# Causal mask matmuls over half the columns, and hidden-layer blocks ordered behind the turned choice, in a one-core transformer block

## The chip, the cores and the metric

One core of one Trainium2 chip runs the whole program. The metric is device microseconds of one execution. The engines are named as in the profile: PE (TensorE matmuls), PEld (its weight loads), DVE (VectorE), ACT (ScalarE), POOL (GpSimd) and SP (the queue that issues all DMAs here).

## The reference, cut to what matters

A block over x of 4 batches x 1024 tokens x 256, with 16 heads of 16, and a top-4-of-16 blockwise feed-forward layer; both branches read the same normalised x:

```python
xn = _layernorm(x)
# attention
q, k, v = heads(xn @ Wq.T + bq), heads(xn @ Wk.T + bk), heads(xn @ Wv.T + bv)
q, k = rope(q), rope(k)
att = softmax(where(tril, q @ k.T / sqrt(16), -inf))
a = merge(att @ v) @ Wo.T + bo
# routed feed-forward, 16 blocks of 64 hidden units
mask = top_k(softmax(xn @ router_w.T + router_b), 4)
h = relu(where(mask, xn @ w1.T + b1, 0))
out = x + a + (where(mask, h, 0) @ w2.T + b2)
```

## The kernel before

**Groups and units.** The work is 16 groups: 4 batches of 4 groups, four heads each. For each group the kernel first forms all scores once to get each query's maximum, then forms the transposed scores again with the negated maximum folded in as two extra rows, exponentiates them and multiplies by the values:

- `max_unit` (L1307 and L1316): scores with queries on partitions, 12 units per group (`MAXU`, widths 512, 384, 256 and 128 keys). DVE reduces each bank to a maximum (L1580).
- `score` (L1362 and L1371): scores with keys on partitions, 12 units per group. ACT takes the exponential of each bank into `probs` (L1118).
- `pv` (L1385): `probs` times the values into `o_bank`; DVE normalises the result (L1612 to L1619).

Two heads run side by side in two strips of 64 rows of the array (`tile_position` row 0 and 64), each strip into its own bank. Units wider than 256 columns put one head in a bank and come in two parts; units of 256 or 128 columns put two heads in a bank (`each` is 2).

**The mask.** A unit on the diagonal gets the causal mask by accumulating a 128x128 square of 0 and -1e30 onto its bank. The square is contracted in two steps of 64 rows, so each such unit or part issues four bf16 matmuls: two steps in two strips. In `max_unit` the identity half is the stationary operand and the triangle half moves (L1316); in `score` the triangle half is stationary and the identity half moves (L1371). Of the identity half of a step, only 64 of the 128 columns are not zero. In a two-head bank each matmul moves 2x128 columns, in a one-head bank 128. Eight of the twelve units of each kind in a group carry a mask: four are one-head units in two parts, four (widths 256 and 128, both halves) are two-head units.

**The dense work.** Between those units PE is given the fp32 work of the feed-forward layer and the projections, as "twins" in the same two strips (L1233): `hid2` (first layer, blocks of w1 in pairs; 2 parts of 8 recorded matmuls), `ffn2` (second layer), `proj2`, `v2` (values and router logits) and `out2` (output projection of the batch before, which reads `rope_sb`, filled from `y_scratch` by DMA). In batches 1 to 3, POOL multiplies the hidden values by gates (L1006), which SP loads back from `gate_scratch`, where the turned choice (`chosenT`: PE transposes at L1205, a DVE copy, a store by SP) was put.

**The order.** All engines run one order that a planner, `arrange()`, writes when the program is made. It keeps a clock in columns of PE (2.4 of them are a nanosecond), with guesses for when banks are read and POOL's chains are done, and emits maxima, scores, `pv` runs, dense work and DVE chores one by one. `group_work(b, g)` lists the dense work of each group with the unit from which it may come; `pull()` brings feed-forward work (`ffn2`, `hid2`) or a `proj2` forward from later groups when a group's list has run dry. PE, DVE, ACT and POOL each follow that order through semaphores; nothing is reordered when the program runs. In the planner a mask costs

```python
masks = 0 if i > 3 and c == 0 else 2 * P
for at in fill_pair(what, (w + masks) * each // PAIR):
```

that is 256 columns for a one-head pair of banks and 512 for a two-head pair.

SP's queue is written out by hand. At the start of a batch after the first it issues, in this order: the maxima of the group, the query and key stacks of the group after next, `store_chosen`, `store_y` of the last half group of the batch before, `load_y` of it, then four loads of gates.

Of the kernel before, what the change touches and what calls it, by code (L numbers as in the profile page):

```python
# [9 lines left out]
BF16 = mybir.dt.bfloat16  # L10
# [64 lines left out]
AHEAD = NU * GH + 8  # L75
SWITCH, SWAP = 480, 600
V_LEAD, S_LEAD = 2000, 2000
# [91 lines left out]
def after(k, works):  # L169

    return [(k, what) for what in works]


def group_work(b, g):
# [3 lines left out]
    if g == 0:  # L178
        if b:
            w += after(0, [("chosenT", b)] + hid2(b, 0, 0)) + after(4, out2(b - 1, 0, 2))  # L180
            w += after(5, hid2(b, 0, 2, 4)) + after(7, out2(b - 1, 4, 6) + hid2(b, 0, 6))
        else:
            w += after(0, hid2(b, 2, 0, 2, 4, 6) + ffn2(b, 4))
# [86 lines left out]
def arrange():  # L270
# [68 lines left out]
    def do_max():  # L339
        nonlocal maxed, heads  # L340
        what = maxima[maxed]
        n, k = what[1:3]
        i, c, w = MAXU[k]
        order.append(what)
        maxed += 1
        each = GH // MAX_PARTS[k]
        heads += each
        masks = 0 if i > 3 and c == 0 else 2 * P
        for at in fill_pair(what, (w + masks) * each // PAIR):
            read(what, at, each // PAIR * 5 * w // 2 + 190)  # L350
        if k in (3, NU - 1) and what[3] == MAX_PARTS[k] - 1:
            order.append(("maxT", n, k // 4 and 1))
            ready["vector"] += CHORE["maxT"]
            placed[n, k // 4 and 1] = ready["vector"] + PLACE

    def do_score():
# [5 lines left out]
        scored += each  # L362
        columns = each // PAIR * (width(k) + (2 * P if diagonal(*UNITS[k]) else 0))
        for at in fill_pair(what, columns):
# [30 lines left out]
    def work_ready(what):  # L395
        kind, b = what[0], what[1:2] != () and what[1]
        if kind in TWIN_PARTS and what[-1] >= TWIN_PARTS[kind] // 2:
            return swapped[what[:-1]] <= clock
        if kind == "ffn2" and b:
            t, part = what[2:]  # L400
# [200 lines left out]
def block_kernel(nc, x, wqT, bq, wkT, bk, wvT, bv, woT, bo, rwT, rb, w1T, b1, w2T, b2,  # L601
                 cos_c, sin_c, ident_c, identb_c, tri_halves_c, eye_halves_c, sel_c, wo_last_c, term_scratch, max_scratch, y_scratch, gate_scratch, out):
    with ExitStack() as ctx:
# [26 lines left out]
        identb = sb("identb", [P, P], BF16)  # L630
        tri_halves = sb("tri_halves", [P, 2, P], BF16)
        eye_halves = sb("eye_halves", [P, 2, P], BF16)
        gates = sb("gates", [P, 2, FB, QTR], BF16)
# [91 lines left out]
        def _(sp):  # L725
# [19 lines left out]
            sp.dma_start(sel, sel_c).then_inc(mask_in, 16)  # L745
            sp.dma_start(tri_halves[:], tri_halves_c).then_inc(mask_in, 16)
            sp.dma_start(eye_halves[:], eye_halves_c).then_inc(mask_in, 16)
            sp.dma_start(w1_sb[:], w1T.rearrange("(k p) n -> p k n", p=P)).then_inc(w1_in, 16)
# [411 lines left out]
        def _(pe):  # L1160
# [124 lines left out]
            def out_twin(b, t, part):  # L1285
# [6 lines left out]
                if part == 1:  # L1292
                    last.then_inc(m_fill, 2)

            def max_unit(n, k, p):

# [13 lines left out]
                if mask:  # L1310
                    squares = [bank[:, 0:each * w].rearrange("p (d w) -> p d w", w=w)[:, :, w - P:] for bank in pair]
                    for step in range(2):
                        for s in range(PAIR):
                            rows = slice(s * STRIP, (s + 1) * STRIP)
                            square = tri_halves[rows, step, None, :].broadcast_to([STRIP, each, P])
                            last = nc.tensor.matmul(squares[s], eye_halves[rows, step, :], square, start=False, stop=(step == 1),  # L1316
                                                    tile_position=(s * STRIP, 0))
                last.then_inc(m_fill, PAIR)
# [29 lines left out]
            def score(n, k, p):  # L1348
# [16 lines left out]
                if mask:  # L1365
                    squares = [bank[:, 0:each * w].rearrange("p (d w) -> p d w", w=w)[:, :, 0:P] for bank in pair]
                    for step in range(2):
                        for s in range(PAIR):
                            rows = slice(s * STRIP, (s + 1) * STRIP)
                            eye = eye_halves[rows, step, None, :].broadcast_to([STRIP, each, P])  # L1370
                            last = nc.tensor.matmul(squares[s], tri_halves[rows, step, :], eye, start=False,  # L1371
                                                    stop=(step == 1), tile_position=(s * STRIP, 0))
                last.then_inc(s_fill, PAIR)
# [45 lines left out]
            for what in FIRST:  # L1419
# [4 lines left out]
                if what == ("chosenT", 0):  # L1424
                    pe.wait_ge(mask_in, 64)
                if what == ("hid", 0, 0, 0):
# [22 lines left out]
        def _(dve):  # L1449
# [244 lines left out]
            turn_halves(0, 3)  # L1694
            dve.wait_ge(mask_in, 64)
            for what in STEPS:
# [20 lines left out]
def constants():  # L1717
# [17 lines left out]
    def strips(square):  # L1735
# [3 lines left out]
    return {"cos": cos, "sin": sin, "ident": eye, "identb": eye.astype(bf),   # L1739
            "tri_halves": strips(tri[:, HALF - P:]).astype(bf), "eye_halves": strips(eye).astype(bf),  # L1740
            "sel": sel.astype(bf)}
# [32 lines left out]
```

## Time and profile before

| what | value |
|---|---|
| three timed runs | 798.91, 801.75, 803.65 us (median 801.75) |
| the profiled execution | 798.72 us, span 796.9 us |
| mean granted TensorE clock | 0.989 of full |
| busy share of the span | PE 95%, DVE 71%, ACT 52%, POOL 32% |

The profiled execution's own time is 1.8 us more than the span from its first to its last instruction. The trace's times count from the first instruction. A PE row's start and duration overlap with its neighbours', because matmuls are pipelined; what a group of matmuls costs is read from where the next group's matmuls begin and end.

### The profile page before, as it was taken

The page shows a single profiled execution, that of the slowest core. Times are in us where ns is not written, and L with a number is a line of the kernel's source. Part 1 is how long each engine was busy: PE and PEld are TensorE (multiplying, and loading weights), DVE is VectorE, ACT ScalarE, POOL GpSimd, SP SyncE. Part 2 cuts the span into 40 slices and gives each one's busy share as a digit, 9 for nine tenths or more (in the row PEclk, how much of TensorE's full clock was granted, in tenths as well). Part 3 has the DMA queues.
Part 4 walks back from the last instruction along what each step waited for, and adds up shares of the span by engine and source line. Part 5 has one row for each costly group of instructions (what it writes and reads, how often), then busy time and mean ns, then how long its engine had stood idle before and what let it go on. Part 6 is the DMA issues. An engine that isn't in the chain of part 4 may idle for free.

```text
span 796.9 us, 18882 instructions
## 1 busy us (share of the span) xinstructions
PE 758.0 (95%) x7467; PEld 507.4 (64%) x7467; DVE 564.1 (71%) x1235; ACT 410.6 (52%) x890; POOL 256.6 (32%) x159
## 2 busy tenths in 40 slices
PE   7989999999989699999999999999999999999998
PEld 3678865555646456666677665756676665677675
DVE  6758858787778568677687777868567677777322
ACT  4404455655563554545455545554656555555573
POOL 3290133664000166751506031935602022011110
PEclk9999999999999799999999999999999999999999
DMA  7982706452251746317071664434254363510012
GB/s 255 300 172 83 175 2 148 172 101 95 61 170 27 153 160 146 151 40 178 5 169 61 118 166 93 128 122 96 81 97 135 67 139 98 135 36 24 5 55 80
DMA packets 60038, 89.66 MB, mean 113 GB/s; under 512 B 13312, under 2 KB 40576, under 8 KB 59952
## 3 DMA queue, kind: packets, MB, share of 16 engines
q1 hardware_dynamic: 59952, 88.46, 42.4%
q8 instruction: 61, 1.00, 0.6%
q14 instruction: 25, 0.20, 0.1%
HBM read 49.81 MB, written 38.63 MB: 111 GB/s over the span
## 4 chain that ended last, share of the span: by engine, by line
PE 85%; DVE 6%; ACT 4%; DMA 2%; issue 2%; SPq 0%; ACTq 0%; DVEq 0%
PE banks L1233 37%; PE o_bank L1385 16%; PE banks L1362 10%; PE banks L1307 9%; PE banks L1371 4%; PE banks L1316 3%; ACT probs L1118 2%; PE banks L1187 2%; DVE row_max L1580 2%; DVE part_max L1580 1%; DMA y_scratch<-o_norm 1%; PE banks L1196 1%; PE banks L1213 1%; ACT hT L1104 1%; DVE max_pcT L1593 1%
## 5 line engine op out<-in xcount | busy, mean ns | idle before, releaser
L1118 ACT ACTIVATE probs<-banks 128x512 f32<-128x512 f32 (+2 forms) x640 | 316.6, 555 | 290.8 <-PE banks L1371 191.0
L1580 DVE TENSOR_REDUCE row_max<-banks 128x1 f32<-128x384 f32 (+3 forms) x384 | 210.4, 596 | 102.0 <-PE banks L1316 101.4
L1580 DVE TENSOR_REDUCE part_max<-banks 128x1 f32<-128x512 f32 x256 | 160.7, 682 | 39.2 <-PE banks L1307 38.1
L1307 PE MATMUL banks<-k_st,q_st 48*128 48x512 f32 (+3 forms) x768 | 175.1, 465 | 8.9 <-issue 2.5
L1362 PE MATMUL banks<-q_st,k_st 50*128 50x512 f32 (+3 forms) x768 | 160.1, 429 | 9.7 <-ACT probs L1118 4.5
L1006 POOL TENSOR_TENSOR hT<-hT,gates 128x512 f32<-128x512 f32 x48 | 55.4, 1159 | 332.8 <-ACT hT L1104 181.7
L1233 PE MATMUL banks<-w_sb,hT 64*128 64x256 f32 x1024 | 139.6, 387 | 0.0
L1385 PE MATMUL o_bank<-probs,v_sb 128*17 128x512 f32 (+3 forms) x1536 | 133.4, 487 | 2.2 <-DVE o_norm L1619 1.1
L1233 PE MATMUL banks<-xnT,w_sb 64*128 64x256 f32 x960 | 129.3, 389 | 3.5 <-ACT hT L1104 1.6
L1307 PEld LDWEIGHTS banks<-k_st,q_st 48*128 48x128 f32 x768 | 79.6, 187 | 54.2 <-issue 27.4
L1233 PEld LDWEIGHTS banks<-xnT,w_sb 64*128 64x128 f32 x960 | 90.7, 186 | 19.7 <-DVE part_max L1580 4.3
L1233 PEld LDWEIGHTS banks<-w_sb,hT 64*128 64x128 f32 x1024 | 99.5, 189 | 5.6 <-issue 0.5
L1362 PEld LDWEIGHTS banks<-q_st,k_st 50*128 50x128 f32 x768 | 76.6, 186 | 39.7 <-issue 13.3
L1385 PEld LDWEIGHTS o_bank<-probs,v_sb 128*17 128x17 f32 x1536 | 40.4, 97 | 86.7 <-issue 60.4
L1104 ACT ACTIVATE hT<-banks,b_sb 128x256 f32<-128x256 f32 x128 | 54.1, 473 | 59.9 <-PE banks L1233 33.2
L1316 PE MATMUL banks<-tri_halves,eye_halves 64*128 64x128 bf16 (+1 forms) x768 | 66.2, 241 | 0.0
L1371 PE MATMUL banks<-eye_halves,tri_halves 64*128 64x128 bf16 (+1 forms) x768 | 65.6, 241 | 0.0
L976 POOL TENSOR_TENSOR rope_sb<-rope_sb,sin_sb 128x1024 f32<-128x1024 f32 x14 | 33.1, 2364 | 92.8 <-DVE rope_sb L1523 92.8
L1612 DVE STREAM_TRANSPOSE o_bank<-o_bank 128x512 f32<-128x512 f32 x31 | 22.6, 729 | 43.6 <-PE o_bank L1385 43.5
L1316 PEld LDWEIGHTS banks<-tri_halves,eye_halves 64*128 64x128 bf16 x768 | 26.1, 96 | 23.6 <-issue 16.3
L1013 POOL TENSOR_SCALAR x_sb<-x_sb,mv,rstd 128x256 f32<-128x256 f32 x24 | 29.1, 1224 | 34.6 <-DVE rstd L1501 34.6
L1233 PE MATMUL banks<-wo_sb,rope_sb 64*128 64x256 f32 x224 | 32.3, 408 | 5.6 <-DMA rope_sb<-y_scratch 5.2
(104 smaller groups left out, 640.5 us busy)
## 6 DMA issues: line engine op xcount, KB each, us to landing
term_scratch<-highs SPq DMA_DIRECT2D x28, 512.0 KB, 3.6
q_st<-term_scratch SPq DMA_DIRECT2D x32, 384.0 KB, 6.3
k_st<-term_scratch SPq DMA_DIRECT2D x32, 384.0 KB, 9.7
y_scratch<-o_norm SPq DMA_DIRECT2D x31, 256.0 KB, 2.9
term_scratch<-rope_sb SPq DMA_DIRECT2D x14, 512.0 KB, 4.4
gates<-gate_scratch SPq DMA_DIRECT2D x24, 256.0 KB, 6.1
acc<-in_x SPq DMA_DIRECT2D x8, 512.0 KB, 3.9
rope_sb<-y_scratch SPq DMA_DIRECT2D x15, 256.0 KB
```

The source lines that it names most:

```text
L976: nc.gpsimd.tensor_tensor(y2, y2, sin_sb[:], ALU.mult).then_inc(rotated, 1)
L1006: nc.gpsimd.tensor_tensor(hT[:, blocks, :], hT[:, blocks, :], gates[:, q % 2, blocks, :], ALU.mult).then_inc(gated, 1)
L1013: nc.gpsimd.tensor_scalar(x_sb[:, t, :], x_sb[:, t, :], mv[:, t, 0:1], rstd[:, t:t + 1], ALU.subtract, ALU.mult).then_inc(xn_ready, 1)
L1104: nc.scalar.activation(hT[:, m, :], filled("hid", b, q, m)[:, 0:QTR], ACT.Relu, bias=b1_sb[:, m:m + 1]).then_inc(s_out, 1)
L1118: nc.scalar.activation(to, heads, ACT.Exp, scale=SCALE).then_inc(s_out, 1)
L1233: last = nc.tensor.matmul(tiles[i][:, 0:moving.shape[-1]], lhsT(rows, k, i), moving, start=not second and k == 0, stop=second and k == las ...
L1307: last = nc.tensor.matmul(pair[s][:, d * w:(d + 1) * w], q_st[rows, at, p * each + d, i * P:(i + 1) * P], k_st[rows, at, p * each + d, c * ...
L1316: last = nc.tensor.matmul(squares[s], eye_halves[rows, step, :], square, start=False, stop=(step == 1), tile_position=(s * STRIP, 0))
L1362: last = nc.tensor.matmul(pair[s][:, d * w:(d + 1) * w], k_st[rows, at, p * each + d, j * P:(j + 1) * P], q_st[rows, at, p * each + d, q0: ...
L1371: last = nc.tensor.matmul(squares[s], tri_halves[rows, step, :], eye, start=False, stop=(step == 1), tile_position=(s * STRIP, 0))
L1385: last = nc.tensor.matmul(o_bank[h * OW:h * OW + VW, q0:HALF], v_sb[:, b % 2, j, g * GH + h, :], probs[:, h, PROBS_AT[u]:PROBS_AT[u] + HAL ...
L1580: nc.vector.tensor_reduce(to, bank, AX.X, ALU.max).then_inc(m_out, 1)
```

## The change

Four edits.

1. `mask_squares` takes the place of both mask loops. The identity half is always the moving operand; in a two-head bank each step moves only the 64 columns of its own half for both heads (2x64 instead of 2x128), in a one-head bank all 128 as before. `max_unit` therefore needs the transposed triangle, `tri_back`, as its stationary operand.
2. `tri_back` is one more constant of 64 KB: one more DMA at the start, before `eye_halves`, and the waits on `mask_in` count 80 instead of 64.
3. The planner costs a mask at 430 columns for either kind of bank.
4. `hid2` of batches 1 to 3 may not be placed before the batch's `chosenT` has been (`gates` is set when it is), and in the first group of a batch `out2` of tiles 0 and 2 comes behind the `hid2` blocks 2 and 4.

```diff
-SWITCH, SWAP = 480, 600
+SWITCH, SWAP, MASK = 480, 600, 430
...
-            w += after(0, [("chosenT", b)] + hid2(b, 0, 0)) + after(4, out2(b - 1, 0, 2))
-            w += after(5, hid2(b, 0, 2, 4)) + after(7, out2(b - 1, 4, 6) + hid2(b, 0, 6))
+            w += after(0, [("chosenT", b)] + hid2(b, 0, 0)) + after(5, hid2(b, 0, 2, 4))
+            w += after(5, out2(b - 1, 0, 2)) + after(7, out2(b - 1, 4, 6) + hid2(b, 0, 6))
...
-        masks = 0 if i > 3 and c == 0 else 2 * P
-        for at in fill_pair(what, (w + masks) * each // PAIR):
+        masks = 0 if i > 3 and c == 0 else MASK
+        for at in fill_pair(what, w * each // PAIR + masks):
...
-        columns = each // PAIR * (width(k) + (2 * P if diagonal(*UNITS[k]) else 0))
+        columns = each // PAIR * width(k) + (MASK if diagonal(*UNITS[k]) else 0)
...
+        if kind == "hid2" and b and b not in gates:
+            return False
...
             sp.dma_start(tri_halves[:], tri_halves_c).then_inc(mask_in, 16)
+            sp.dma_start(tri_back[:], tri_back_c).then_inc(mask_in, 16)
...
+            def mask_squares(squares, table):
+
+                each = squares[0].shape[1]
+                for step in range(2):
+                    columns = slice(0, P) if each == 1 else slice(step * STRIP, (step + 1) * STRIP)
+                    for s in range(PAIR):
+                        rows = slice(s * STRIP, (s + 1) * STRIP)
+                        eye = eye_halves[rows, step, None, columns]
+                        last = nc.tensor.matmul(squares[s][:, :, columns], table[rows, step, :],
+                                                eye.broadcast_to([STRIP, each, columns.stop - columns.start]), start=False,
+                                                stop=(step == 1), tile_position=(s * STRIP, 0))
+                return last
...
-                    squares = [bank[:, 0:each * w].rearrange("p (d w) -> p d w", w=w)[:, :, w - P:] for bank in pair]
-                    for step in range(2):
-                        for s in range(PAIR):
-                            rows = slice(s * STRIP, (s + 1) * STRIP)
-                            square = tri_halves[rows, step, None, :].broadcast_to([STRIP, each, P])
-                            last = nc.tensor.matmul(squares[s], eye_halves[rows, step, :], square, start=False, stop=(step == 1),
-                                                    tile_position=(s * STRIP, 0))
+                    last = mask_squares([bank[:, 0:each * w].rearrange("p (d w) -> p d w", w=w)[:, :, w - P:] for bank in pair], tri_back)
...
-                    squares = [bank[:, 0:each * w].rearrange("p (d w) -> p d w", w=w)[:, :, 0:P] for bank in pair]
-                    for step in range(2):
-                        for s in range(PAIR):
-                            rows = slice(s * STRIP, (s + 1) * STRIP)
-                            eye = eye_halves[rows, step, None, :].broadcast_to([STRIP, each, P])
-                            last = nc.tensor.matmul(squares[s], tri_halves[rows, step, :], eye, start=False,
-                                                    stop=(step == 1), tile_position=(s * STRIP, 0))
+                    last = mask_squares([bank[:, 0:each * w].rearrange("p (d w) -> p d w", w=w)[:, :, 0:P] for bank in pair], tri_halves)
...
-                    pe.wait_ge(mask_in, 64)
+                    pe.wait_ge(mask_in, 80)
```

## Rows read from the trace of the kernel before

**Rows 1.** The page, part 1: busy us (share of span) and instructions.

```profile
PE 758.0 (95%) x7467; PEld 507.4 (64%) x7467; DVE 564.1 (71%) x1235; ACT 410.6 (52%) x890; POOL 256.6 (32%) x159
```

**Rows 2.** Windows: start:end, length, busy us by engine, then granted clock, DMA share, GB/s.

```profile
60.00:780.00 720.00, 690.94 (x7069) 461.77 (x7064) 517.58 (x1102) 385.42 (x832) 225.07 (x139) 0.99 0.40 103
193.00:208.00 15.00, 14.90 (x184) 10.25 (x180) 10.67 (x22) 8.83 (x20) 0.00 (x0) 1.00 0.02 3
208.00:250.00 42.00, 35.97 (x379) 20.86 (x380) 33.05 (x92) 26.11 (x65) 0.00 (x0) 1.00 0.42 110
265.80:276.00 10.20, 4.75 (x20) 3.30 (x22) 3.69 (x7) 3.50 (x8) 0.72 (x1) 0.50 0.61 143
```

**Rows 3.** Waits of the whole span: who for whom, us in total, times, longest.

```profile
ACT probs L1118 <- PE banks L1371: 191.0, 145, 5.8
POOL hT L1006 <- DMA gates<-gate_scratch: 151.1, 3, 87.6
DVE row_max L1580 <- PE banks L1316: 101.4, 113, 8.0
...
PE banks L1233 <- DMA rope_sb<-y_scratch: 5.2, 1, 5.2
```

**Rows 4.** Groups by line and shape, PE: count, busy us and mean ns.

```profile
L1371 PE MATMUL banks<-eye_halves,tri_halves 64*128 64x128 bf16 x512 | 39.0, 223 | 0.0
...
L1371 PE MATMUL banks<-eye_halves,tri_halves 64*128 64x256 bf16 x256 | 26.6, 275 | 0.0
```

**Rows 5.** Timeline of PE, two stretches: start, us, line, operation, count.

```profile
765.83 0.40 PE L1371 MATMUL banks<-eye_halves,tri_halves 64*128 64x256 bf16 x4
766.06 1.03 PE L1233 MATMUL banks<-w_sb,hT 64*128 64x256 f32 x8
...
782.19 0.30 PE L1371 MATMUL banks<-eye_halves,tri_halves 64*128 64x128 bf16 x4
782.31 1.09 PE L1233 MATMUL banks<-wo_sb,rope_sb 64*128 64x256 f32 x8
```

**Rows 6.** Timeline of the weight loads in the same two stretches.

```profile
765.83 0.12 PEld L1371 LDWEIGHTS banks<-eye_halves,tri_halves 64*128 64x128 bf16 x4
765.96 0.73 PEld L1233 LDWEIGHTS banks<-w_sb,hT 64*128 64x128 f32 x8
...
782.18 0.13 PEld L1371 LDWEIGHTS banks<-eye_halves,tri_halves 64*128 64x128 bf16 x4 [0.19 <-issue]
782.26 0.75 PEld L1233 LDWEIGHTS banks<-wo_sb,rope_sb 64*128 64x128 f32 x8
```

**Rows 7.** Timeline of PE around the start of batch 1; idle before in brackets.

```profile
195.16 1.13 PE L1233 MATMUL banks<-xnT,w_sb 64*128 64x256 f32 x8
...
204.72 1.09 PE L1233 MATMUL banks<-xnT,w_sb 64*128 64x256 f32 x8
...
251.42 0.61 PE L1205 MATMUL banks<-identb,chosen 128*16 128x128 bf16 x8
...
266.60 0.72 PE L1362 MATMUL banks<-q_st,k_st 50*128 50x512 f32 x2
272.53 2.08 PE L1233 MATMUL banks<-wo_sb,rope_sb 64*128 64x256 f32 x8 [5.22 <-DMA rope_sb<-y_scratch]
...
303.58 1.02 PE L1233 MATMUL banks<-w_sb,hT 64*128 64x256 f32 x7
```

**Rows 8.** Timeline of SP's DMA issues around the start of batch 1.

```profile
257.87 0.43 SPq L850 DMA_DIRECT2D gate_scratch<-chosenT  x1
258.35 0.41 SPq L872 DMA_DIRECT2D y_scratch<-o_norm  x1
267.87 0.62 SPq L883 DMA_DIRECT2D rope_sb<-y_scratch  x1
```

**Rows 9.** Waits of SP in the first 30 us.

```profile
SPq L778 <- ACT highs L1071: 3.8, 2, 2.9
```

**Rows 10.** Timeline of POOL, first multiplications by gates of batch 1.

```profile
287.15 2.28 POOL L1006 TENSOR_TENSOR hT<-hT,gates 128x512 f32<-128x512 f32 x2
```

More of the change, by code:

```diff
@@ L601, in block_kernel @@
 def block_kernel(nc, x, wqT, bq, wkT, bk, wvT, bv, woT, bo, rwT, rb, w1T, b1, w2T, b2,
-                 cos_c, sin_c, ident_c, identb_c, tri_halves_c, eye_halves_c, sel_c, wo_last_c, term_scratch, max_scratch, y_scratch, gate_scratch, out):
+                 cos_c, sin_c, ident_c, identb_c, tri_halves_c, tri_back_c, eye_halves_c, sel_c, wo_last_c, term_scratch, max_scratch, y_scratch, gate_scratch, out):
     with ExitStack() as ctx:
@@ L631, in block_kernel @@
         tri_halves = sb("tri_halves", [P, 2, P], BF16)
+        tri_back = sb("tri_back", [P, 2, P], BF16)
         eye_halves = sb("eye_halves", [P, 2, P], BF16)
@@ L1694, in _ @@
             turn_halves(0, 3)
-            dve.wait_ge(mask_in, 64)
+            dve.wait_ge(mask_in, 80)
             for what in STEPS:
@@ L1739, in constants @@
     return {"cos": cos, "sin": sin, "ident": eye, "identb": eye.astype(bf),
-            "tri_halves": strips(tri[:, HALF - P:]).astype(bf), "eye_halves": strips(eye).astype(bf),
+            "tri_halves": strips(tri[:, HALF - P:]).astype(bf), "tri_back": strips(tri[:, HALF - P:].T).astype(bf), "eye_halves": strips(eye).astype(bf),
             "sel": sel.astype(bf)}
```

## Prediction

> **What bounds the kernel now.** I read the page's busy shares first: PE is busy 95% of the span, DVE 71%, ACT 52% [rows 1]. A busy share can hide waits, so the windows come next: between 60 and 780 us, where start and end play no part, PE is busy 690.94 of 720 us, 29 us idle in all [rows 2]. Then the waits, to see who waits for whom where the masks lie: ACT waits 191.0 us for the mask matmuls of `score`, DVE 101.4 us for those of `max_unit` [rows 3]. So on the diagonal units the readers of the banks are waiting for PE, and time taken from a mask there is time taken from the path. Last the places where PE itself waits: one wait stands out, 5.2 us, once, for `rope_sb` from `y_scratch` [rows 3]; the timeline puts it at the start of batch 1, ahead of the `out2` that begins at 272.53 [rows 7].
>
> **Edit 1, the masks: which.** Four two-head units of each kind in each of 16 groups make 2 x 4 x 16 = 128 sets of four mask matmuls that change; the table by shape has 256 such matmuls in `score`, four to a set, so 64 sets, and `max_unit` as many [rows 4]. The one-head sets keep their 128 columns; that `max_unit` swaps stationary and moving operand costs nothing, because the table gives the two lines like times and the loads stay bf16 of 128 columns.
>
> **What one set costs.** After the change a two-head set moves 128 columns per matmul, as a one-head set does now, so the trace of before has the price. A two-head set keeps PE busy 26.6 / 64 = 0.416 us, a one-head set 39.0 / 128 = 0.305 us [rows 4]: 0.111 us less, which over 128 sets would be 14.2 us. But the set isn't alone. The next work on the same strips needs fp32 weights, and their loads start 0.13 us after the set's first load where the set has two heads, 0.08 us after it where it has one [rows 6]: the loads begin during the set's last step, so a longer step hides more of them. I therefore measure through the work behind: from the first mask matmul to the end of the next eight fp32 matmuls it is 766.06 + 1.03 - 765.83 = 1.26 us behind a two-head set and 782.31 + 1.09 - 782.19 = 1.21 us behind a one-head set [rows 5]. That is 0.05 us a set, 128 x 0.05 = 6.4 us. I take this end and not 0.111, since it is the whole sequence as the kernel runs it. Some of it PE will wait away for ACT or DVE; PE is idle 4% of the stretch [rows 2], so I give back 0.5 us and keep -5.9 us. Bounds: 0 (if two runs of 64 columns take as long as two of 128) and -14.2 us.
>
> A rule of the Trainium skill speaks for the larger end: TensorE: Matmul & The Clock Gate (Part 3, The mechanism) says that a weight load overlaps running matmuls only where its row group differs. By it the fp32 loads would wait for the mask's end in either kernel and the sum of this edit would be the full stream; the rows, where the loads start within the set, don't agree with it here. Another speaks against the edit: PSUM — Partial Sum Buffer (Specifications) says that any non-contiguous access slows matmuls significantly, and the new output is two separate runs of 64; by it the sum would be near 0, and no run here shows runs that short.
>
> **Edit 2, a constant more.** One DMA issue on SP takes about 0.43 us [rows 8]. SP later waits 3.8 us in two waits for ACT before it stores the first pieces [rows 9], so the issue is hidden: 0; uncovered it costs 0.4 us, more only by the 64 KB in the queues. I take 0, at most +0.5.
>
> **Edit 4, the hidden-layer blocks.** For batch 1 the order of before pulls `hid2` blocks 0 and 2 ahead of `chosenT`: four parts between 195.16 and 204.72, each of eight fp32 matmuls [rows 7]. Eight such matmuls add 1.26 - 0.416 = 0.84 us to a two-head set and 1.21 - 0.305 = 0.90 to a one-head set [rows 4, 5]; at 0.86 four parts are 3.4 us. They go behind `chosenT` at 251.42, and `out2` 0 and 2 come behind `hid2` 2 and 4. In batches 2 and 3 only block 0 moves, by a few steps, across no wait of PE: 0.
>
> Where they lay, 193 to 208, PE was busy 14.90 of 15 us, with DVE at 10.67 and ACT at 8.83 [rows 2]: taking 3.4 us out shortens that stretch, unless the one behind it, 208 to 250, where PE is already idle 6 of 42 us, lacks the filler. I give back 1.0 us for that. Where they go, PE has a hole: after the scores at 266.60 it waits 5.22 us for `y` [rows 7]. When `y` lands is not set by PE's dense work: SP stores the chosen at 257.87, then `o_norm` at 258.35, and can issue the load of `rope_sb` only at 267.87 [rows 8], all after `chosenT`. So the landing stays 21.1 us behind `chosenT` (272.53 - 251.42), and 3.4 us of work put in between shrinks the wait to about 1.8 us. Gain 3.4 - 1.0 = 2.4 us.
>
> That hole also cost clock: from 265.8 to 276.0 the granted clock was 0.50 of full [rows 2], the 1.2 of the two levels of 1.2 and 2.4 GHz. Of these 10.2 us 5.2 were the wait, and the other 5.0 us did 2.5 us of work: 2.5 us lost, as the `out2` part of 2.08 us for eight matmuls shows against 1.03 to 1.09 elsewhere [rows 5, 7]. With a short wait I expect the clock to stay up: -2.5. Edit 4 in sum: -4.9 us, bounds 0 (stall and clock stay) and -5.2 - 2.5 = -7.7 us.
>
> What is queued behind: the gates. POOL waited 151.1 us for gates in three waits, the longest 87.6 [rows 3], because two multiplications stood in its queue before their `chosenT`. In the whole list of waits PE waits for POOL nowhere, so ending that wait gives PE nothing: 0. The danger is the other way, that multiplications now come too late for `ffn2`; those of batch 1 ended at 287.15 + 2.28 = 289.43 [rows 10], PE's first `ffn2` began at 303.58 [rows 7], so 14 us are spare.
>
> **Edit 3, the planner's costs.** A one-head mask is costed at 430 instead of 256 columns, a two-head one at 430 instead of 512. Per group that is 16 x 174 - 8 x 82 = +2128 columns; at 2.4 columns a nanosecond 0.9 us, over 16 groups 14 us of the planner's clock. No instruction is added, but the order changes everywhere. What it can win is the rest of PE's idle time, 29.1 - 5.2 = 23.9 us; what it can lose is of the same kind. No row shows another order. I take 0 and plus or minus 5 us, a fifth of that.
>
> **The sum.** 798.7 (the profiled execution's own time) - 5.9 - 4.9 = 787.9 us. That execution lies 3.0 us below the median of the runs shown and 0.2 us below their lowest. I add half of that distance, 1.5, for a median of new runs: 789.4 us.
>
> **The rivals.**
>
> A. *The mask's whole stream is saved.* The loads behind a set are not exposed, and 128 x 0.111 = 14.2 us go: 789.4 - 8.3 = 781.1. For it: the difference in busy time [rows 4]. Against: the starts of the loads, and 0.05 us through the next eight matmuls [rows 5, 6]. It is what the Trainium skill's rule on loads (TensorE: Matmul & The Clock Gate) would give.
>
> B. *The order gives it back.* The masks save 5.9, but the stretch 208 to 250, already 14% idle, starves without the pulled blocks, the wait for `y` stays, and new waits for banks take the rest: 798.7 - 5.9 + 1.5 = 794.3, with up to 5 us from the new order 799.3. For it: in 208 to 250 PE is the one that is idle [rows 2]. Against: the work put behind `chosenT` can only cover the hole.
>
> C. *The change doesn't do what it says.* Runs of 64 are no cheaper: only edit 4 counts, 798.7 - 4.9 + 1.5 = 795.3. For it: no row has such runs. It is what the Trainium skill's rule on access patterns (PSUM — Partial Sum Buffer) would give. Against: two-head sets of width 256 write two separate runs now, and their 0.111 us above one-head sets is plain stream.
>
> D. *Slower: the gates come late.* All four multiplications of a batch's first quarter now follow `chosenT` and the load of gates, and on POOL they may stand behind normalisation and bias. Should `ffn2` reach PE before they end, PE stands in order, and the clock falls as at 265.8: a hole like that one costs 5.2 + 2.5 = 7.7 us. In one batch that gives 797 (789.4 + 7.7); in all three 789.4 + 23.1 = 812.5. It decides from the point where the multiplications end over 14 us later against `ffn2` than now, in at least two batches. Against: those 14 us, and that batches 2 and 3 already have most blocks behind `chosenT`.
>
> **How the numbers follow.** Chances: the forecast 0.58 (784 to 793), A 0.08, B 0.18, C 0.07, D 0.09. I predict 789.4 us, the likeliest case. The range is 780 to 798: down to A, up through C and most of B; that leaves out D and the tail of B, under 0.2. Half a per cent, 4 us, is about what a measurement of this kernel can tell from no change. Faster by more: the forecast 0.57, A 0.08, C 0.05, B 0.04 = 0.74; within: 0.01 + C 0.02 + B 0.13 + D 0.01 = 0.17; slower: D 0.08 and B 0.01 = 0.09.
>
> **What the new profile would show.** Two-head mask sets with PE busy 0.31 us instead of 0.416; from a set's start through eight fp32 matmuls 1.21, not 1.26. No PE wait of 5 us for `rope_sb` at the start of batch 1, a granted clock of 1.00 there, and POOL's longest wait for gates far under 87.6 us. PE idle between 60 and its end at or below 24 us. Wrong would be: a new PE wait of microseconds, above all for hidden values that POOL multiplies, a stretch of half clock elsewhere, or two-head sets that stay at 0.41 us.

## The result and the profile after

The changed kernel took 831.92 us (median; 829.48 to 834.29), the kernel before 801.62 us beside it: a ratio of 1.0376 (95% interval 1.0343 to 1.0409), 30 us slower where 12 us faster was forecast. The profiled execution took 830.22 us, its span 828.4 us.

The page of the kernel after: its span, the busy shares (against [rows 1]), the granted clock in 40 slices, and the two groups of mask matmuls.

```profile
span 828.4 us, 18881 instructions
...
PE 772.9 (93%) x7467; PEld 513.4 (62%) x7467; DVE 569.9 (69%) x1235; ACT 412.2 (50%) x890; POOL 256.7 (31%) x159
...
PEclk9999999999979699999999999999999998699999
...
L1307 PE MATMUL banks<-eye_halves,tri_back 64*128 64x128 bf16 x768 | 60.9, 226 | 0.0
L1307 PE MATMUL banks<-eye_halves,tri_halves 64*128 64x128 bf16 x768 | 59.9, 225 | 0.0
```

The masks did what the diff says: all 1536 move 128 columns, and the 66.2 + 65.6 us that the two lines were busy before are 120.8. Yet PE is busy 14.9 us longer in all, at a lower clock, and idle 828.4 - 772.9 = 55.5 us instead of 796.9 - 758.0 = 38.9. A small ledger keeps these apart: idle is span less PE's busy time; the clock's part is the span times what the granted clock lacks of full; the rest is work at full clock. It is rough, because idle time at half clock stands in both of the first two.

| kernel | idle | clock's part | rest | span |
|---|---|---|---|---|
| before (clock 0.989) | 38.9 | 8.8 | 749.2 | 796.9 |
| after (clock 0.963) | 55.5 | 30.7 | 742.2 | 828.4 |
| difference | +16.6 | +21.9 | -7.0 | +31.5 |

The masks' gain is in the rest. What was lost, 38.5 us, is idle time and clock. Where, the windows of the kernel after say (columns as in [rows 2]): four stretches of the whole span, then 60 to 811 us, and the pieces with a low clock at the two places that are read below.

```profile
0.00:218.00 218.00, 200.98 (x1773) 134.19 (x1773) 161.30 (x362) 103.10 (x226) 84.79 (x49) 0.98 0.50 138
218.00:367.00 149.00, 133.67 (x1247) 82.84 (x1246) 105.56 (x240) 71.80 (x150) 46.05 (x29) 0.90 0.45 117
367.00:686.00 319.00, 309.97 (x3220) 210.33 (x3221) 233.69 (x503) 173.66 (x381) 106.14 (x67) 0.99 0.41 107
686.00:828.40 142.40, 128.31 (x1236) 86.02 (x1228) 69.35 (x134) 63.66 (x134) 19.71 (x15) 0.93 0.20 57
60.00:811.00 751.00, 706.42 (x7079) 468.01 (x7074) 521.92 (x1100) 390.37 (x840) 225.12 (x139) 0.96 0.37 99
267.50:277.80 10.30, 9.03 (x46) 6.26 (x46) 8.45 (x18) 3.23 (x6) 0.00 (x0) 0.50 0.83 143
284.60:291.50 6.90, 5.71 (x26) 3.67 (x30) 2.04 (x4) 1.70 (x4) 2.43 (x3) 0.51 0.89 191
694.20:701.00 6.80, 4.42 (x28) 3.29 (x28) 1.68 (x4) 2.05 (x5) 0.29 (x1) 0.50 0.02 5
704.40:711.30 6.90, 4.88 (x20) 1.67 (x24) 5.75 (x7) 3.66 (x8) 2.11 (x1) 0.51 0.78 195
718.10:725.00 6.90, 6.90 (x55) 3.55 (x58) 3.87 (x6) 3.35 (x8) 0.00 (x0) 0.51 0.02 5
```

Two stretches of the kernel before, to set against the second and the last of these:

```profile
215.00:359.00 144.00, 129.92 (x1266) 81.40 (x1262) 103.94 (x232) 71.23 (x154) 54.55 (x33) 0.95 0.46 124
679.00:796.90 117.90, 114.61 (x1190) 80.62 (x1190) 62.02 (x126) 63.02 (x132) 13.92 (x12) 1.00 0.20 55
```

Of +31.5 us, 24.5 lie in the last stretch (142.4 against 117.9), 5 at the start of batch 1 and 3 ahead of it; the long middle is 1 us shorter. The last stretches do not hold quite the same work, 1236 matmuls against 1190: in the ledger the 24.5 us are 14.1 - 3.3 = 10.8 of idle time, some 10 of clock (142.4 x 0.07) and some 4 of work that the new order has left for the end. In both losing stretches the clock falls, to 0.50 in pieces, the lower of its two levels of 1.2 and 2.4 GHz. The last of those pieces, 718.1 to 725.0, has PE busy all of its 6.9 us.

The waits of the kernel after, PE's own longest and POOL's for gates (against [rows 3]):

```profile
PE banks L1373 <- DMA q_st<-max_scratch: 7.6, 1, 7.6
PE banks L1373 <- ACT probs L1122: 6.5, 15, 0.8
PE banks L1373 <- DVE part_max L1585: 5.0, 7, 1.9
PE banks L1237 <- DMA rope_sb<-y_scratch: 4.9, 1, 4.9
...
POOL hT L1010 <- DMA gates<-gate_scratch: 74.0, 2, 48.2
```

POOL's longest wait for gates fell from 87.6 to 48.2 us, and PE waits for POOL nowhere. But PE's wait for `y` stayed (4.9 against 5.2), and a new one of 7.6 us stands at the last batch, for the rows of maxima. Both are waits for a DMA; the timelines show why these were issued late. First PE in the kernel after (columns as in [rows 7]):

```profile
242.31 1.02 PE L1209 MATMUL banks<-identb,chosen 128*16 128x128 bf16 x8
...
285.79 2.08 PE L1237 MATMUL banks<-wo_sb,rope_sb 64*128 64x256 f32 x8 [4.94 <-DMA rope_sb<-y_scratch]
...
696.58 0.80 PE L1373 MATMUL banks<-q_st,k_st 50*128 50x512 f32 x2 [7.58 <-DMA q_st<-max_scratch]
```

SP's issues around these two places (against [rows 8]):

```profile
265.60 1.09 SPq L839 DMA_DIRECT2D max_scratch<-max_pcT  x2
268.75 1.22 SPq L801 DMA_DIRECT2D q_st<-term_scratch  x2
270.02 0.90 SPq L801 DMA_DIRECT2D k_st<-term_scratch  x2
270.96 0.43 SPq L854 DMA_DIRECT2D gate_scratch<-chosenT  x1
271.44 0.41 SPq L876 DMA_DIRECT2D y_scratch<-o_norm  x1
280.91 0.63 SPq L887 DMA_DIRECT2D rope_sb<-y_scratch  x1
...
686.47 0.38 SPq L776 DMA_DIRECT2D out<-acc  x1
689.41 0.37 SPq L765 DMA_DIRECT2D acc<-in_x  x1
690.43 1.07 SPq L839 DMA_DIRECT2D max_scratch<-max_pcT  x2
694.73 0.57 SPq L845 DMA_DIRECT2D q_st<-max_scratch  x2
```

And on DVE, when what SP stores was ready:

```profile
249.56 0.72 DVE L1624 STREAM_TRANSPOSE o_norm<-o_bank 128x512 f32<-128x512 f32 x1
265.38 0.19 DVE L1599 SCALAR_TENSOR_TENSOR max_pcT<-max_turn,max_pcT 128x32 f32<-128x32 f32 x1
...
681.80 0.19 DVE L1599 SCALAR_TENSOR_TENSOR max_pcT<-max_turn,max_pcT 128x32 f32<-128x32 f32 x1
```

In the kernel before, the same maxima of batch 1:

```profile
252.71 0.19 DVE L1594 SCALAR_TENSOR_TENSOR max_pcT<-max_turn,max_pcT 128x32 f32<-128x32 f32 x1
```

*Batch 1.* The chosen were turned by 244, and `o_norm` was ready at 250.28, but SP stored neither before 270.96. It stood at the instruction ahead of them, the store of the group's maxima, and these came off DVE only at 265.57. In the order of before they stood a few steps ahead of `chosenT`; in the new one they came off DVE 23 us behind the turn of the chosen at 242.31. So `y` landed 43.5 us behind that turn instead of 21.1. Counted from the maxima the two landings are alike: 285.79 - 265.57 = 20.2 us, and 272.53 - 252.90 = 19.6 before.

*Batch 3.* The maxima were ready at 681.99, and SP issued their store at 690.43, 8.4 us later: ahead of it in the hand-written queue stand the store of `acc` for the second half of the batch before (686.47, when DVE's last sums after `out2` were done) and the reload (689.41, when that store had landed). PE reached that group's scores and waited 7.58 us.

The Trainium skill (DMA: Bandwidth & Descriptors, Anatomy of one DMA — SWDGE (gpsimd) path) notes, beside its account of transfers that GpSimd issues, that DMA engines wait on no semaphore: any such wait happens on the issuing sequencer ahead of the dispatch. The trace agrees for SP: what stood behind the waiting store on SP was late, with the data lying ready for 21.2 and 8.4 us.

### The profile page after: what moved, and what is told of

The parts are those of the page before. It is cut to its first block, busy times and chain, and to the rows that moved or that the text cites. A ratio compares the mean times of both kernels' runs of the same rounds, so it can differ in the third digit from the quotient of the medians.

```text
span 828.4 us, 18881 instructions
## 1 busy us (share of the span) xinstructions
PE 772.9 (93%) x7467; PEld 513.4 (62%) x7467; DVE 569.9 (69%) x1235; ACT 412.2 (50%) x890; POOL 256.7 (31%) x159
## 4 chain that ended last, share of the span: by engine, by line
PE 83%; DVE 8%; ACT 4%; DMA 3%; issue 2%; SPq 0%; ACTq 0%; DVEq 0%
PE banks L1237 36%; PE o_bank L1390 16%; PE banks L1373 11%; PE banks L1324 9%; PE banks L1307 5%; ACT probs L1122 3%; DVE row_max L1585 2%; PE banks L1191 2%; DVE max_pcT L1599 1%; DVE part_max L1585 1%; DMA y_scratch<-o_norm 1%; PE banks L1200 1%; PE banks L1217 1%; PE banks L1181 1%; DVE max_pcT L1598 1%
## 5 line engine op out<-in xcount | busy, mean ns | idle before, releaser
L1324 PE MATMUL banks<-k_st,q_st 48*128 48x512 f32 (+3 forms) x768 | 181.0, 478 | 10.6 <-DVE part_max L1585 2.9
L1373 PE MATMUL banks<-q_st,k_st 50*128 50x512 f32 (+3 forms) x768 | 163.6, 438 | 22.6 <-DMA q_st<-max_scratch 7.6
L1390 PE MATMUL o_bank<-probs,v_sb 128*17 128x512 f32 (+3 forms) x1536 | 138.7, 503 | 0.0
L1237 PE MATMUL banks<-xnT,w_sb 64*128 64x256 f32 x960 | 131.5, 392 | 1.2 <-DVE part_max L1585 0.5
L1324 PEld LDWEIGHTS banks<-k_st,q_st 48*128 48x128 f32 x768 | 81.3, 192 | 55.4 <-issue 23.7
L1373 PEld LDWEIGHTS banks<-q_st,k_st 50*128 50x128 f32 x768 | 79.1, 193 | 55.2 <-issue 16.7
L1237 PEld LDWEIGHTS banks<-xnT,w_sb 64*128 64x128 f32 x960 | 91.7, 189 | 13.6 <-PE banks L1237 2.5
L1307 PE MATMUL banks<-eye_halves,tri_back 64*128 64x128 bf16 x768 | 60.9, 226 | 0.0
L1307 PE MATMUL banks<-eye_halves,tri_halves 64*128 64x128 bf16 x768 | 59.9, 225 | 0.0
L1307 PEld LDWEIGHTS banks<-eye_halves,tri_back 64*128 64x128 bf16 x768 | 27.0, 98 | 23.6 <-issue 17.5
```

The costliest lines, as they stand in the source:

```text
L1237: last = nc.tensor.matmul(tiles[i][:, 0:moving.shape[-1]], lhsT(rows, k, i), moving, start=not second and k == 0, stop=second and k == las ...
L1307: last = nc.tensor.matmul(squares[s][:, :, columns], table[rows, step, :], eye.broadcast_to([STRIP, each, columns.stop - columns.start]), ...
L1324: last = nc.tensor.matmul(pair[s][:, d * w:(d + 1) * w], q_st[rows, at, p * each + d, i * P:(i + 1) * P], k_st[rows, at, p * each + d, c * ...
L1373: last = nc.tensor.matmul(pair[s][:, d * w:(d + 1) * w], k_st[rows, at, p * each + d, j * P:(j + 1) * P], q_st[rows, at, p * each + d, q0: ...
L1390: last = nc.tensor.matmul(o_bank[h * OW:h * OW + VW, q0:HALF], v_sb[:, b % 2, j, g * GH + h, :], probs[:, h, PROBS_AT[u]:PROBS_AT[u] + HAL ...
```

## The experiments

Names below: the new masks (edits 1 and 2), the new costs (edit 3), the rule that `hid2` follows `chosenT` and the later place of `out2` (both edit 4). Ratios are against the kernel before, run beside it.

### Each edit by itself

**e1: new masks, the planner and so the order of before.** The diff's `mask_squares` and `tri_back`, nothing else.

> Only the narrow masks and the constant they need; the planner and so the order of all engines are those of the kernel before. Theory (the masks pay, the new order costs): 4 to 7 us faster than before, ratio 0.991 to 0.995, two-head mask sets at 0.31 us of PE time, and granted clock as before. Rival (the narrow masks themselves cost: short runs, or less activity and so a lower clock): not faster, ratio 1.00 to 1.02, with half-clock stretches that the kernel before does not have.

Measured: 797.56 us, 0.9948 (0.9929 to 0.9967), 4.2 us faster. The timeline of PE, a two-head set and the eight fp32 matmuls behind it (against [rows 5]):

```profile
762.31 0.29 PE L1305 MATMUL banks<-eye_halves,tri_halves 64*128 64x128 bf16 x4
762.43 1.08 PE L1235 MATMUL banks<-w_sb,hT 64*128 64x256 f32 x8
```

From the first to the end it is 762.43 + 1.08 - 762.31 = 1.20 us, against 1.26 before. In the ledger the rest falls by 7.1, while idle time rises by 3.1 and the clock's part by 1.5. e1 and e15 have one order on PE and differ by 2.3 in the rest, so one execution gives it to a few us; over all runs it is 749.2 to 751.1 in the four kernels with the old masks (before, e2, e3, e4) and 739.2 to 744.9 in the fourteen with the new ones.

**e2: new costs alone**, with the masks of before (in `score` the like).

```diff
-        masks = 0 if i > 3 and c == 0 else 2 * P
-        for at in fill_pair(what, (w + masks) * each // PAIR):
+        masks = 0 if i > 3 and c == 0 else 430
+        for at in fill_pair(what, w * each // PAIR + masks):
```

> Only the planner's cost of a mask is 430 for either kind of bank; masks and the list of dense work as before. Theory a (the slower order comes from the blocks held behind the turned choice): within 5 us of before, ratio 0.994 to 1.006. Theory b (it comes from the costs): 15 to 36 us slower, ratio 1.02 to 1.045.

Measured: 816.95 us, 1.021 (1.0172 to 1.0249). No instruction differs from before, only the order: idle 45.7, clock's part 18.7, rest 750.1.

**e3: edit 4 alone**, with the masks and costs of before.

```diff
+        if kind == "hid2" and b and b not in gates:
+            return False
```

(and the two lines of `group_work` as in the change)

> Only the hidden-layer blocks held behind the turned choice and out2 placed behind blocks 2 and 4; masks and costs as before. Theory a (these make the order slow, because the stores of the batch before come later and the maxima's rows stand behind them on SP): 15 to 36 us slower, ratio 1.02 to 1.045, with a PE wait of several us for rows of maxima. Theory b (the costs do it): within 5 us of before.

Measured: 809.58 us, 1.0125 (1.0087 to 1.0162), between the two theories. No wait for the rows of maxima stands in the trace, and the wait for `y` is shorter than before (3.1 against 5.2):

```profile
PE banks L1235 <- DMA rope_sb<-y_scratch: 3.1, 1, 3.1
```

```profile
208.00:250.00 42.00, 36.88 (x332) 21.28 (x330) 30.65 (x97) 20.83 (x51) 9.66 (x8) 0.88 0.40 109
```

Much of what e3 loses lies in the stretch that now lacks the pulled blocks: from 220.2 to 239.0 us PE is given no dense work between scores and `pv`, and 208 to 250 us ran at a clock of 0.88, where before it was 1.00 [rows 2]. By an estimate from these two values that is 42 x 0.12 = 5.0 us; in the ledger of the whole execution the clock's part is 15.3 against 8.8 and idle time 40.3 against 38.9. `y` landed at 276.32, 37.3 us behind the turn of the chosen (239.01) and 19.6 behind the maxima (256.71).

**e4: edits 3 and 4, masks of before**: the order of the changed kernel without its gain.

> The whole order of the changed kernel, with the wide masks of before. If order and masks add up: the changed kernel's 832 us plus the 4 to 7 us that the masks save, 836 to 839, ratio 1.043 to 1.047. If the narrow masks are the cause of the loss: near before, ratio 0.99 to 1.01.

Measured: 835.96 us, 1.0437 (1.0415 to 1.0459). So the new order costs 35 us, and the masks take off 0.6% in it as they take off 0.5% in the old one. The two edits that change only the order do more harm together (+4.4%) than their sum (2.1 + 1.3).

### A bad draw, or a kind of order

A small change of a cost can move many steps of the order, so one slow order could be chance. **e5, e6**: e1 with a one-head mask costed at 262 or 266 instead of 256. **e11, e12**: the changed kernel with 425 or 435 instead of 430. (In `score` the like.)

```diff
-        masks = 0 if i > 3 and c == 0 else 2 * P
+        masks = 0 if i > 3 and c == 0 else 262
```

> The narrow masks with the planner as before, but its cost of a mask nudged from 256 to 262 columns per head, a change of 2% that says nothing true of the chip. Theory (the order of before is one good draw, and any other order that the planner writes is a worse one): 5 to 20 us slower than the narrow masks alone in the order of before (797.6), so 802 to 818, ratio to before 1.00 to 1.02. Rival (the loss belongs to the cost of 430 and to the moved blocks, not to change as such): 795 to 800, ratio 0.992 to 0.998.

> The same with 266 in place of 256, 4% off, a second draw. Theory (any other order is worse): 802 to 818, and not the same time as with 262. Rival (only the true edits lose): 795 to 800.

> The changed kernel with 425 in place of 430 for every mask set, a nudge of 1%. If the edits make every order slow: 825 to 838, as the changed kernel. If its 832 us is one bad draw among orders: over 6 us from it, 805 to 826, ratio 1.005 to 1.03.

> The same with 435, a second draw. If the edits make every order slow: 825 to 838. If 832 us is a bad draw: 805 to 826, and not the time of 425.

Measured: e5 800.12 us, 0.9992 (0.9964 to 1.002); e6 799.31 us, 0.9987 (0.9959 to 1.0014); e11 831.51 us, 1.0362 (1.0309 to 1.0415); e12 830.31 us, 1.036 (1.0299 to 1.042). These are fewer draws than four. Of the 1350 steps that `arrange()` writes, e5 has 844 at another place than e1, and e6 has the order of e5, with other banks; e11 has 209 at another place than the changed kernel, and e12 has the changed kernel's own order, with other banks. So one other order of the old kind costs 2 to 4 us against e1, and one near neighbour of the new order is as slow as it. That speaks for a loss that belongs to this kind of order, and e2, e3 and e9 are slower orders too, but so few do not rule out chance.

### Which part of edits 3 and 4

**e8: e1 and the rule alone**, `out2` where it was.

> Narrow masks, and of the order's edits only the rule that no hidden-layer block is placed before the turned choice; out2 stays from unit 4, ahead of blocks 2 and 4, and the costs are those of before. If the moved out2 does the harm of that edit: near the narrow masks alone, 796 to 801, ratio 0.993 to 0.999. If the rule itself starves the stretch before the choice: 803 to 812, ratio 1.002 to 1.013, with more idle and half clock between 190 and 260 us.

Measured: 801.91 us, 1.0017 (0.9988 to 1.0046): some 4 us over e1, between the two cases expected. In the ledger the clock's part is higher (16.7 against 10.3) and idle time lower (38.5 against 42.0).

**e9: e1, one-head masks costed at 430, two-head ones at 512 as before. e10: e1, one-head 256, two-head 430.**

```diff
+        masks = 0 if i > 3 and c == 0 else (430 if each == PAIR else 512)
+        for at in fill_pair(what, w * each // PAIR + masks):
```

> Narrow masks in the list of before; only the planner's cost of a one-head mask set is 430 columns, a two-head set stays at 512. Theory (dearer one-head sets make the planner's clock run ahead of the readers', and that spoils the order): most of the loss of the costs edit, 808 to 818, ratio 1.01 to 1.022. Rival (a draw like any other): 798 to 804, ratio 0.995 to 1.004.

> Narrow masks in the list of before; only the cost of a two-head mask set is 430, a one-head set stays at 256. Theory (the one-head costs do the harm): 796 to 804, ratio 0.994 to 1.003. Rival (the two-head costs do it): 808 to 818.

Measured: e9 818.38 us, 1.0167 (1.0085 to 1.0249); e10 800.38 us, 0.9976 (0.9945 to 1.0007). The dearer one-head mask costs some 20 us against e1 (e9's four runs lie between 809.90 and 823.29); the cheaper two-head mask is within what a nudge does. e9 has the two waits of the changed kernel without edit 4, so with `out2` where it was:

```profile
PE banks L1371 <- DMA q_st<-max_scratch: 5.1, 1, 5.1
...
PE banks L1235 <- DMA rope_sb<-y_scratch: 4.8, 1, 4.8
```

### The two waits on SP's queue

These change no engine's order but SP's: what was ready goes ahead of what waits. **e7**: the changed kernel, with the rows of maxima of the group after the batch's first ahead of the store of `acc`. **e13**: the changed kernel, in batch 1 with `y` ahead of the maxima. **e14**: both. **e15**: e1 with e13's edit. **e16**: e9 with both.

```diff
 e7, for b > 0, ahead of store_out(b - 1, 1) instead of behind load_acc(b, 1)
+                    place_maxima(n + 1, 1)
 e13, ahead of place_maxima(n, 1); behind store_chosen(b) these two only for b > 1
+                if b == 1:
+                    store_y(n - 1, 1)
+                    load_y(b - 1, 1, 2, 4)
```

> The changed kernel, but SP issues the second maxima of the second group of batches 1 to 3 before it waits to store the second half of the batch before, not after. Theory (with out2 moved back, that store and the reload behind it hold up the rows of maxima, and PE's wait of 7.6 us for them and the half clock behind it follow): that wait goes, idle time of PE down by 6 to 8 us, half clock down by 7 to 20 us, in all 9 to 17 us faster than the changed kernel, 815 to 823, ratio to before 1.017 to 1.027. Rival (the wait is only passed on to the next queue): 828 to 834.

Measured: 827.14 us, 1.0317 (1.0278 to 1.0356). The wait for the rows is

```profile
PE banks L1375 <- DMA q_st<-max_scratch: 1.9, 1, 1.9
```

instead of 7.6, and the kernel is 4.8 us faster than the changed one (4.7 by the ratios, give or take 4). That is half of the 9 to 17 expected: in the ledger idle time falls by 6.3 and the clock's part does not fall (33.9 against 30.7).

> The changed kernel, but at the start of batch 1 SP stores o_norm and loads rope_sb before it waits for the second maxima of that group, not behind them, the stacks and the chosen. Theory (PE's wait of 4.9 us for rope_sb is SP's order: o_norm was ready 22 us before SP stored it): that wait goes, and some of the half clock around it, in all 4 to 9 us faster than the changed kernel's 832, so 823 to 828, ratio to before 1.027 to 1.034. Rival (the transfers crowd each other and the wait stays): 829 to 834.

Measured: 825.33 us, 1.0287 (1.0252 to 1.0322), 6.6 us faster than the changed kernel (7.1 by the ratios, give or take 4). The timeline of SP in e13: `y` no longer stands behind the maxima.

```profile
257.02 0.34 SPq L876 DMA_DIRECT2D y_scratch<-o_norm  x1
259.07 0.62 SPq L887 DMA_DIRECT2D rope_sb<-y_scratch  x1
...
272.34 1.10 SPq L839 DMA_DIRECT2D max_scratch<-max_pcT  x2
```

PE's wait for `y` is gone. This execution, 830.13 us, was the slowest of e13's four, and its ledger (idle 53.9, clock's part 34.0) does not show the gain: ahead of the edit's place, from 193 to 208 us, it ran at a clock of 0.83, the changed kernel at 1.00. The gain rests on the times of the four runs.

> Both changes of SP's order in the changed kernel: rope_sb early at batch 1, and the second maxima of the second group ahead of the store of the second half. Theory (what stands in SP's queue is most of the loss): 812 to 822, ratio 1.015 to 1.026, idle time of PE near 40 us. Rival (the rest is an order that starves PE between its readers, whatever SP does, and the clock follows it): 822 to 829.

Measured: 818.28 us, 1.022 (1.0185 to 1.0255): 13.6 us of the 30 come back. The longest PE waits and the last stretch of e14:

```profile
PE banks L1379 <- ACT probs L1128: 6.5, 15, 0.8
PE banks L1379 <- DVE part_max L1591: 5.6, 7, 2.5
```

```profile
686.00:818.40 132.40, 123.39 (x1202) 82.40 (x1200) 68.60 (x132) 63.37 (x134) 19.71 (x15) 0.96 0.23 61
```

No wait for a DMA is among them any more (the longest for the rows is 1.1 us). The last stretch is 10 us shorter than in the changed kernel and still 14.5 longer than before. Against e1 the ledger of the profiled executions has 4.8 us more of idle time, 16.7 more of the clock's part and 2.5 more of the rest, so what is left is half clock in the main. One place of it, against the longest such place of the kernel before: PE's windows from the end of one fp32 matmul of the dense work to the start of the next, first in e14, then before.

```profile
689.10:716.00 26.90, 22.00 (x174) 9.46 (x174) 17.75 (x29) 14.42 (x30) 5.79 (x3) 0.81 0.59 130
665.00:681.50 16.50, 15.21 (x204) 9.32 (x204) 13.53 (x32) 11.22 (x25) 2.36 (x1) 1.00 0.40 118
```

For 26.9 us e14 gives PE no dense work; PE is idle 4.9 of them, at a clock of 0.81. In the changed kernel this place is 699.7 to 726.0.

> The narrow masks in the order of before, with rope_sb loaded early at batch 1. Theory (the 4.5 us wait there is SP's order, and the half clock beside it goes with it): 4 to 7 us faster than the narrow masks alone (797.6), 790 to 794, ratio to before 0.986 to 0.991: faster than both kernels. Rival (the load only collides with the stacks and the gates): 796 to 800.

Measured: 796.53 us, 0.9945 (0.9926 to 0.9965), against e1's 0.9948. The wait is gone here too (idle 37.1 instead of 42.0), and nothing is won, where 4 to 7 us were expected. PE and a window of e15:

```profile
279.03 0.71 PE L1183 MATMUL banks<-ident,x_sb 128*128 128x128 f32 x4 [2.13 <-POOL x_sb L1019]
```

```profile
280.00:293.70 13.70, 13.28 (x80) 6.60 (x82) 5.15 (x8) 5.55 (x12) 10.74 (x9) 0.52 0.57 182
```

PE now comes 2.13 us early for POOL's normalised input, and behind that wait the clock is at half for 13.7 us, in which PE is busy 13.28.

> The narrow masks with one-head sets costed at 430 (818.4 alone), with both changes of SP's order. Theory (the dearer costs lose through the same two places in SP's queue): PE's waits of 5.1 us for maxima and 4.8 us for rope_sb go, 803 to 810, ratio 1.002 to 1.01. Rival (the costs lose elsewhere, in many small waits for banks and the clock that falls with them): 811 to 819.

Measured: 809.21 us, 1.0095 (1.0069 to 1.012): 9 us below e9 by the medians and 6 by the ratios, which with e9's wide spread is not clear of noise, and still 12 over e1. Both waits are gone.

e1 and e15 are the best versions found, some 4 us faster than the kernel before and 34 faster than the changed one.

## Why the prediction was wrong

- **Edit 1: right in kind, a little large.** The set with its eight fp32 matmuls was forecast at 1.21 us and took 1.20; PE's work fell by 7.0 us (after) and 7.1 (e1), against 6.4. The time fell by 4.2 (2.6 to 5.7) instead of 5.9, so the 0.5 us to give back was probably too small: between the two profiled executions e1's idle time and clock took 4.6 us. Rivals A and C did not happen. The full stream of 14.2 us isn't saved; it would be by the rule of the Trainium skill (TensorE: Matmul & The Clock Gate, Part 3, The mechanism) that weight loads overlap running matmuls only where the row group differs. Two runs of 64 columns are no dearer: over all mask matmuls of e1, a third of which write two runs, the means of the two kinds are 224 and 222 ns, where the contiguous ones alone took 224 and 223 before. The rule of the Trainium skill (PSUM — Partial Sum Buffer, Specifications) that any non-contiguous access slows matmuls significantly is not borne out at this length of run.
- **Edit 2: no cost that can be told**; e1 contains it.
- **Edit 3 is the first step that failed.** "I take 0 and plus or minus 5 us" sized a new order by a fifth of the idle time still to be won. A loss is not bounded by that: alone the costs took 15 us (e2), by way of the one-head cost (e9, not e10), and with edit 4 the new order took 35 (e4). No row showed another order, and so the bound came from nothing; e5, the order of a mere nudge, already moved the time by 2 to 4 us.
- **Edit 4 is the second, in three terms.** Predicted -4.9; alone it cost +8 by the medians, +10 by the ratio (e3). First, "so the landing stays 21.1 us behind `chosenT`" took a distance in one order for a property of the queue. In [rows 8] the stores of the chosen and of `y` come at 257.87 and 258.35, although `o_norm` was ready there at 248.44: what they waited for was the store of the maxima ahead of them on SP, which stands first in the list of SP's issues. The landing kept its distance to the maxima (19.6 us before and in e3, 20.2 in the changed kernel), and the wait was 3.1 us in e3 and 4.94 in the changed kernel instead of 1.8. e13, which moves only that store and load, gets 6.6 us back. Second, the 1.0 us given back for a lack of filler in 208 to 250 us was too small: in e3 the clock there fell to 0.88, some 5 us. Third, the clock did not stay up at batch 1, where it fell to half in two pieces.
- **The gates: right, and worth nothing**, as forecast: POOL's longest wait fell to 48.2 us, and PE nowhere waits for POOL's multiplications, so D, the only slower rival, was right in sign and not in mechanism.
- **Rival B was the nearest in mechanism.** It named a starved stretch without the pulled blocks, a wait for `y` that stays and new waits for banks, and all three are in the trace. But it ended at 799.3 us, as it took the same 5 us for the most that an order can lose.
- **Not foreseen at all**: the wait for the rows of maxima of the last batch, behind SP's store of `acc`. e7 shows the link (7.6 to 1.9 us), and that it is worth some 5 us alone. It comes with the costs and not with the later `out2`: e9 has it (5.1 us) with `out2` in its old place, e3 has the later `out2` and no such wait.
- **The idle forecast**: 24 us or less between 60 us and the end; it was 751 - 706.42 = 44.6.

What stays open: 818.28 - 797.56 = 20.7 us of the new order remain with both SP waits removed (e14 against e1). By the ledger they are in the main half clock, with short waits for banks, in part where the order gives PE no dense work for long. No run here takes such a place away, or tells whether the waits cause the low clock or only go with it, nor why a dearer one-head mask makes orders that wait more.

## What to carry to other kernels

A transfer's lateness is read from the instruction at which its issuing queue stands, not from its distance to some event: list what is ahead of it in the queue and when each of those becomes ready in the new order. Where a change edits both the work and the costs of a planner that writes the whole order, time the work in the old order first; here the better masks alone gain 0.5%, and the "truer" costs lose several times that. A new order can lose more (35 us in e4) than the idle time that was left to win (23.9 us): idle time rose, and the clock fell with it.

## What the runs showed of the hardware

- Two matmul runs of 64 columns took as long as one of 128 at these sizes: 222 and 224 ns a record over all mask matmuls of e1, 223 and 224 for the contiguous ones before. The next fp32 work begins 0.12 us after the set's first matmul in e1, as behind the one-head set before (782.31 - 782.19).
- Half clock (1.2 of 2.4 GHz) was seen without an idle PE: from 718.1 to 725.0 us of the kernel after PE is busy 6.90 of 6.90 us at a granted clock of 0.51. In the 6.8 us ahead of that it was busy 6.32 us at 1.00, and in the 6.9 us ahead of these 4.88 us at 0.51. In e15 a wait of 2.13 us stands ahead of 13.7 us at 0.52.
- Removing PE's wait for `y` moved the time by nothing in one order (e15, a wait of 4.5 us in e1) and by 6.6 us in another (e13, a wait of 4.9 us).
